# An adapter and ternary feed-forward kernel: host-turned weights and x, weight preparation in halves on four engines, first two tiles projected early

**Profile.** One profiled execution on the slowest core, in us unless ns is written; L12 is line 12 of the kernel. 1 busy time (PEld: TensorE's weight loads), 2 busy tenths in 40 slices (PEclk: granted clock), 3 DMA queues, 4 the chain that ended last, 5 costly groups with the idle time before them and its releaser, 6 DMA issues.

```text
span 106.6 us, 2732 instructions
## 1 busy us (share of the span) xinstructions
PE 92.5 (87%) x668; PEld 63.1 (59%) x669; DVE 88.9 (83%) x249; ACT 83.8 (79%) x153; POOL 83.9 (79%) x70
## 2 busy tenths in 40 slices
PE   4988698899977999999899989999999988775890
PEld 4965677756643665666465746556565644564860
DVE  1028379958999999999899999999999999999881
ACT  1324487375999999999999899989998989999600
POOL 3392393897999999999898989898898989968200
PEclk9999999999999999999999999999999999999999
DMA  0999993011141001322323140504131130311112
GB/s 8 181 322 334 394 410 123 6 49 50 48 101 52 0 6 49 102 69 79 106 51 110 37 127 20 148 12 136 48 99 57 42 98 0 98 53 45 55 52 98
DMA packets 11771, 10.34 MB, mean 97 GB/s; under 512 B 3058, under 2 KB 11378, under 8 KB 11762
## 3 DMA queue, kind: packets, MB, share of 16 engines
q1 hardware_dynamic: 11472, 10.10, 30.4%
q10 hardware_dynamic: 290, 0.14, 0.6%
HBM read 8.13 MB, written 2.10 MB: 96 GB/s over the span
## 4 chain that ended last, share of the span: by engine, by line
DVE 37%; issue 21%; PE 18%; ACT 8%; DMA 6%; DVEq 5%; SPq 2%; ACTq 0%
DVE z_max L497 12%; DMA gate_raw<-in_L_ffn_w_gate 6%; DVE y_max L443 4%; PE y_ps L757 4%; ACT relu L364 3%; DVE o_sb L558 3%; PE up_ps L732 3%; DVE q_t L543 2%; DVE o_scale L536 2%; PE o_ps L775 2%; ACT gate_rounded L307 2%; PE gate_ps L689 2%; PE up_ps L689 2%; DVE z_scale L512 2%; PE gate_ps L720 2%
## 5 line engine op out<-in xcount | busy, mean ns | idle before, releaser
L270 POOL TENSOR_TENSOR prod_g<-prod,g_all 128x1024 f32<-128x1024 f32 x16 | 37.9, 2367 | 1.7 <-DVE prod L483 0.6
L278 POOL TENSOR_TENSOR prod<-ru,relu 128x640 f32<-128x640 f32 x15 | 23.1, 1543 | 0.9 <-DVE ru L491 0.5
L775 PE MATMUL o_ps<-down_t,q_t 128*128 128x256 bf16 x120 | 15.7, 274 | 4.7 <-DVE q_t L543 3.3
L497 DVE TENSOR_REDUCE z_max<-prod_g 128x1 f32<-128x1024 f32 x16 | 19.4, 1212 | 0.0
L334 ACT ACTIVATE z_q<-prod_g,z_scale 128x1024 f32<-128x1024 f32 x15 | 17.3, 1152 | 2.2 <-DVE z_scale L512 2.2
L732 PE MATMUL up_ps<-up_t,q_t 128*128 128x512 bf16 x64 | 16.4, 378 | 2.2 <-DVE prod L483 2.2
L775 PEld LDWEIGHTS o_ps<-down_t,q_t 128*128 128x128 bf16 x120 | 10.6, 98 | 11.8 <-DVE q_t L543 6.2
L757 PE MATMUL y_ps<-w_eff,x_t 128*128 x64 | 17.3, 393 | 0.2 <-DVE w_eff L431 0.2
L372 ACT ACTIVATE squares<-prod 128x1024 bf16<-128x1024 f32 x16 | 17.0, 1063 | 0.2 <-DVE prod L483 0.2
L364 ACT ACTIVATE relu<-gate_ps 128x1024 f32<-128x1024 f32 x16 | 16.5, 1029 | 0.1
L720 PE MATMUL gate_ps<-gate_t,q_t 128*128 128x512 bf16 x64 | 16.4, 379 | 0.0
(11 more groups left out here) (86 smaller groups left out, 154.2 us busy)
## 6 DMA issues: line engine op xcount, KB each, us to landing
x_in<-in_x SPq DMA_DIRECT2D x16, 128.0 KB, 2.0
out<-o_sb SPq DMA_DIRECT2D x15, 128.0 KB, 1.7
x_res<-in_x SPq DMA_DIRECT2D x14, 128.0 KB, 2.1
gate_raw<-in_L_ffn_w_gate SPq DMA_DIRECT2D x1, 1024.0 KB, 5.9
up_raw<-in_L_ffn_w_up SPq DMA_DIRECT2D x1, 1024.0 KB, 8.1
down_raw<-in_L_ffn_w_down SPq DMA_DIRECT2D x1, 1024.0 KB, 9.0
g_all<-in_L_ffn_subln_weight SPq DMA_DIRECT2D x1, 512.0 KB, 9.8
w_raw<-in_L_cond_W SPq DMA_DIRECT2D x1, 256.0 KB, 4.1
```

Of the source, the lines that this page charges most:

```text
L270: nc.gpsimd.tensor_tensor(prod_g[j][:], prod[j][:], g_all[:], ALU.mult).then_inc(s_pg, 1)
L278: nc.gpsimd.tensor_tensor(prod[j][:, SQ:I], ru[j][:, SQ:I], relu[j][:, SQ:I], ALU.mult).then_inc(s_prodg, 1)
L497: nc.vector.tensor_reduce(z_max[j][:], prod_g[j][:], AX.X, ALU.max, apply_absolute_value=True).then_inc(s_zmax, 1)
L775: last = nc.tensor.matmul(ps, q2_t[j][:, b * P:(b + 1) * P], down_t[:, b, :], start=(b == 0), stop=(b == KI - 1))
```

**Old kernel.**

| what | value |
|---|---|
| time, median of 3 (lowest to highest) | 108.55 us (108.46 to 108.58) |
| the profiled execution: its time, its span | 108.38 us, 106.6 us |
| granted PE clock over the span | 1.00 |
| busy in 0 to 10 us | DVE 2.79, ACT 2.37, POOL 4.94 |
| busy in 10 to 20 us | DVE 7.26, ACT 6.97, POOL 5.75 |
| busy in 20 to 30 us | DVE 7.82, ACT 6.84, POOL 8.88 |
| busy in 43.18 to 48.00 us (4.82 us, one slot) | DVE 4.68, PE 4.56 |
| busy in 63.07 to 72.88 us (9.81 us, one turn of the loop) | DVE 9.48, ACT 9.29, PE 9.19, POOL 8.94 |
| gate_raw, 1 MB, from issue to landing | 5.9 us |

**Reference program.**

```python
# x: (16, 128, 256); one adapter index per tile of 128 rows; 8 adapters of rank 16
H = einsum('btd,od->bto', x, W)                       # W: 256 x 256
xa = einsum('btd,brd->btr', x, A[adapter_idx])
y = H + einsum('btr,bor->bto', xa, Bm[adapter_idx]) * scalings[adapter_idx]
def activation_quant(v):
    scale = 127.0 / clip(max(abs(v), axis=-1), 1e-5)
    return clip(round(v * scale), -128.0, 127.0) / scale
def weight_quant(w):                                  # ternary, one scale for each matrix
    scale = 1.0 / clip(mean(abs(w)), 1e-5)
    return clip(round(w * scale), -1.0, 1.0) / scale
def bit_linear(v, w):
    return activation_quant(v) @ weight_quant(w).T
gate, up = bit_linear(y, w_gate), bit_linear(y, w_up) # 256 -> 1024
a = up * square(relu(gate))
a = a * rsqrt(mean(square(a)) + 1e-6) * subln_weight
out = x + bit_linear(a, w_down)                       # 1024 -> 256
```

**Patch.**

- The host hands over x turned (beside x as it was, for the residual), W, A and B turned, and the three ternary matrices turned and cut in halves. The turns on PE, the copy of x by ACT, the copies out of PSUM and the loads of single x tiles go; x and the residual each come in a few long loads.
- Each ternary matrix is prepared in two halves of 128x1024. ACT sums and scales half 0, DVE sums half 1 and rounds half 0, POOL scales and rounds half 1, DVE clips both. For down, POOL rounds both halves.
- The effective weights are made by products over 32 rows (two adapters, of which one is masked out) in place of 128.
- Tiles 0 and 1 are projected from W and from their own adapter product, ahead of most effective weights.
- All slots are written out; the hardware loops go.

The diff, cut to its core (of the removed lines, few are shown; the pipeline's steps themselves differ only in their loop arguments, in that the turn of x and its copy are gone, and in the buffers of x and the residual):

```diff
+    X_PARTS = ((0, 2), (2, 4), (4, 8), (8, 16))
+    RES_PARTS = ((0, 4), (4, 10), (10, 16))
...
+        lora_ps = [gate_ps[:, 0:HALF], gate_ps[:, HALF:I], z_bank[:], up_ps[:, 0:HALF],
+                   up_ps[:, HALF:I], gate_ps[:, 0:HALF], gate_ps[:, HALF:I], z_bank[:]]
+        lora_of = [0, 2, 4, 6, 1, 3, 5, 7]
...
         @block.sync
+            load_x(0)
+            load_weights(0, 0, gate_wt)
+            load_weights(0, 1, gate_wt)
+            load_weights(1, 0, up_wt)
+            load_weights(1, 1, up_wt)
+            load_x(1)
+            load_weights(2, 0, down_wt)
+            load_weights(2, 1, down_wt)
             sp.dma_start(g_all[:], norm_w.rearrange("(o i) -> o i", o=1).broadcast_to((P, I))).then_inc(s_g, 16)
+            load_x(2)
+            load_residual(0)
+            load_x(3)
+            load_residual(1)
+            load_residual(2)
...
         @block.gpsimd
-            for n in range(NA):
-                nc.gpsimd.tensor_scalar(a_own[:, n, :], a_rows[:], s_own[:, n:n + 1], 1.0, ALU.mult, ALU.mult).then_inc(s_aown, 1)
-            scale_weights(0)
-            round_weights(0)
-            round_weights(1)
-            scale_weights(2)
-            round_weights(2)
+            scale_weights(0, 1)
+            round_weights(0, 1)
+            scale_weights(1, 1)
+            round_weights(1, 1)
+            scale_weights(2, 1)
+            round_weights(2, 1)
+            round_weights(2, 0)
...
+            for n in range(TILES + 1):
+                run(times_norm, n - 1)
+                if n < LAST:
+                    run(times_relu, n)
+                run(norm_root, n - 1)
...
         @block.scalar
             act.dma_start(s_all[:], lora_s.rearrange("(o n) -> o n", o=1).broadcast_to((P, NA))).then_inc(s_s, 16)
             act.dma_start(idx_sb[:], adapter_of.rearrange("(o b) -> o b", o=1)).then_inc(s_idx, 16)
+            act.dma_start(a_rows[:], lora_a).then_inc(s_a, 16)
+            act.dma_start(b_t[:], lora_bt).then_inc(s_b, 16)
+            act.dma_start(a_cols[:], lora_at).then_inc(s_ac, 16)
+            act.dma_start(w_t[:].rearrange("p (k d) -> p k d", k=KD), cond_wt).then_inc(s_w, 16)
+            act.wait_ge(s_idx, 16)
+
+            def keep_xa(t, j):
+
+                adapter = nc.scalar.value_load(idx_sb[0:1, t:t + 1], min_val=0, max_val=NA - 1)
+                if t == 0:
+                    act.wait_ge(s_sown, 1)
+                act.wait_ge(s_xa, t + 1)
+                nc.scalar.activation(xa_sb[t][:], xa_ps[t], ACT.Identity,
+                                     scale=s_own[:, bass.ds(adapter, 1)]).then_inc(s_xak, 1)
...
+            keep_xa(0, 0)
+            keep_xa(1, 1)
             sum_abs(0)
...
+            round_y(0, 0)
+            scale_weights(0)
+            keep_q1(0, 0)
+            sum_abs(1)
+            round_y(1, 1)
+            scale_weights(1)
+            sum_abs(2)
...
+                if n == 2:
+                    scale_weights(2)
...
         @block.vector
+            def round_weights(n, h):
+
+                dve.wait_ge(s_mul[n][h], 1)
+                nc.vector.tensor_scalar(ffn_near[n][h][:], ffn_raw[n][h][:], -MAGIC, None, ALU.add).then_inc(s_rnd[n][h], 1)
+
+            def clip(n, h, dst):
+
+                dve.wait_ge(s_rnd[n][h], 1)
+                nc.vector.tensor_scalar(dst, ffn_near[n][h][:], 1.0, -1.0, ALU.min, ALU.max).then_inc(s_clip[n], 1)
...
+            add_weights(0)
+            add_weights(1)
+            largest_y(0, 0)
+            step_y(0, 0)
+            inverse_step_y(0, 0)
+            sum_abs(0)
+            add_weights(5)
+            mean(0)
+            add_weights(6)
+            inverse_cube(0, 0)
+            round_weights(0, 0)
+            clip(0, 0, gate_t[0][:])
+            sum_abs(1)
+            clip(0, 1, gate_t[1][:])
+            largest_y(1, 1)
+            step_y(1, 1)
             mean(1)
+            inverse_step_y(1, 1)
+            add_weights(2)
+            inverse_cube(1, 1)
+            round_weights(1, 0)
+            clip(1, 0, up_t[0][:])
+            add_weights(3)
...
+            clip(1, 1, up_t[1][:])
...
+            add_weights(4)
+            add_weights(7)
+            sum_abs(2)
...
+            for n in range(2, TILES):
+                if n == 2:
+                    relu_times_up(0, 0)
+                    product_by_square(0, 0)
+                run(largest_y, n)
...
+                if n == 2:
                     mean(2)
...
+                if n == 3:
+                    clip(2, 1, down_t[1][:].rearrange("p b o -> p (b o)"))
+                    clip(2, 0, down_t[0][:].rearrange("p b o -> p (b o)"))
...
         @block.tensor
+            def lora(n):
+
+                g, e = lora_of[n] // 2, lora_of[n] % 2
+                pe.wait_ge(s_apar, e + 1)
+                if n == 4:
+                    pe.wait_ge(s_xak, 2)
+                if n >= 5:
+                    pe.wait_ge(s_weff, (1, 2, 5)[n - 5])
+                rows = slice(2 * R * g, 2 * R * (g + 1))
                 for k in range(KD):
+                    last = nc.tensor.matmul(lora_ps[n][:, k * D:(k + 1) * D], a_par[rows, e, k * P:(k + 1) * P], b_t[rows, :],
                                             start=True, stop=True)
                 last.then_inc(s_lora, 1)
+
+            def project_early(t):
+
+                pe.wait_ge(s_xak, t + 1)
+                if t == 0:
+                    pe.wait_ge(s_w, 16)
+                else:
+                    pe.wait_ge(s_yq, t)
+                for k in range(KD):
+                    nc.tensor.matmul(y_ps, x_t[:, t, k, :], w_t[:, k * D:(k + 1) * D], start=(k == 0), stop=False)
+                nc.tensor.matmul(y_ps, xa_sb[t][:], b_t[:], start=False, stop=True).then_inc(s_y, 1)
...
+            pe.wait_ge(s_x[0], 16)
+            pe.wait_ge(s_ac, 16)
+            times_a(0)
+            times_a(1)
+            pe.wait_ge(s_b, 16)
+            for n in range(4):
+                lora(n)
+            project_early(0)
+            for n in range(4, 7):
+                lora(n)
+            pe.wait_ge(s_ones, 1)
+            total(0)
             pe.wait_ge(s_identh, 1)
...
+            turn_q1(0, 0)
+            project_early(1)
+            gate(0, 0)
+            total(1)
+            lora(7)
+            turn_q1(1, 1)
+            adapter = nc.tensor.value_load(idx_sb[0:1, 2:3], min_val=0, max_val=NA - 1)
+            up(0, 0)
+            project(2, 0, adapter)
+            total(2)
```

More of the change, by code:

```diff
@@ L60, in pair, with part_of @@
             return [sb(f"{name}{n}", shape, dt) for n in range(2)]
+        def part_of(parts, t):
+            return next(n for n, (first, end) in enumerate(parts) if first <= t < end)
         ident = sb("ident", [P, P])
-        ident_b = sb("ident_b", [P, P], BF16)
         ident_h = sb("ident_h", [P, P], F16)
@@ L129, in adapter_ffn @@
[L129 to L138, removed]
+        tot_ps = o_bank[:, 0:3]
+        q_bank = pb("q_ps", [P, HALF])
+        q_ps = q_bank[:].bitcast(F16)[:, 0:D]
+        xa_ps = [q_bank[:, 0:P], up_ps[:, HALF:HALF + P]]
+        lora_ps = [gate_ps[:, 0:HALF], gate_ps[:, HALF:I], z_bank[:], up_ps[:, 0:HALF],
+                   up_ps[:, HALF:I], gate_ps[:, 0:HALF], gate_ps[:, HALF:I], z_bank[:]]
@@ new lines, in adapter_ffn @@
+        lora_of = [0, 2, 4, 6, 1, 3, 5, 7]
+        s_w, s_a, s_ac, s_b, s_s, s_idx, s_g = (
+            sem(n) for n in ("w_loaded", "a_loaded", "a_cols_loaded", "b_loaded", "s_loaded", "idx_loaded", "g_loaded"))
+        s_ffn = [[sem(f"{n}_loaded{h}") for h in range(2)] for n in ("gate", "up", "down")]
+        s_zero, s_ident, s_ones, s_half, s_identh = (
+            sem(n) for n in ("zeros", "ident_made", "ones_made", "half_made", "identh_made"))
+        s_sfrom, s_sown, s_spar, s_apar, s_lora, s_weff, s_xa, s_xak = (
+            sem(n) for n in ("s_from_made", "s_own_made", "s_par_made", "a_par_made", "lora_done", "w_eff_done",
+                             "x_times_a_done", "x_times_a_kept"))
@@ new lines, in adapter_ffn @@
+        s_abs_a, s_abs_v, s_tot, s_mean, s_winv, s_downc, s_mean3, s_floorc = (
+            sem(n) for n in ("abs_summed_by_scalar", "abs_summed_by_vector", "abs_total", "mean_done", "w_inv_done",
+                             "down_c_done", "mean3_inv_done", "floor_c_done"))
+        s_mul = [[sem(f"{n}_scaled{h}") for h in range(2)] for n in ("gate", "up", "down")]
+        s_rnd = [[sem(f"{n}_rounded{h}") for h in range(2)] for n in ("gate", "up", "down")]
+        s_clip = [sem(f"{n}_clipped") for n in ("gate", "up", "down")]
@@ L139, in adapter_ffn @@
+        s_x = [sem(f"x_t_loaded{n}") for n in range(len(X_PARTS))]
+        s_xres = [sem(f"x_res_loaded{n}") for n in range(len(RES_PARTS))]
+        s_y, s_ymax, s_ystep, s_yinv, s_yq, s_qturn, s_q1 = (
+            sem(n) for n in ("y_done", "y_max_done", "y_step_done", "y_inv_done", "y_rounded", "q1_turned", "q1_kept"))
```

(161 more changed lines are left out.)

594 lines of the change are left out of this document (217 added, 377 removed).

**After the run.** Slower: a run takes 17.6% more time than it did.

| | time, median (lowest to highest) | ratio to the kernel before, 95% interval | profiled execution: time, span |
|---|---|---|---|
| before | 108.56 us (108.46 to 108.70) | 1 | 108.38 us, 106.6 us |
| after | 128.04 us (127.79 to 128.34) | 1.1763 (1.1713 to 1.1812) | 128.25 us, 126.5 us |

What follows compares the result with a forecast made beforehand. DVE was taken to set the pace from the first z_max on, and the start to decide the rest: 5.3 + 0.5 - 1.1 = 4.7 us slower, taken as 3.9, giving 112.4 us, range 109.0 to 114.6.

Steps and rivals of the forecast that it cites:

- the forecast's full sum: Whole kernel: 5.3 us later first z_max, plus 0.5 for POOL's own work, less 1.1 for the loops: 4.7 us slower.
- loads might land sooner: Start of the kernel: sooner loads and overlapping waits, for which 3.9 us slower was taken in place of 4.7.
- y of tile 0 at about 10.5 us: Start: y of tile 0 comes far earlier, at about 10.5 us, since its loads are issued first.
- The mean of down after the first ru: Start: mean of down at about 28.5 us; POOL waits for it, first prod moves from 24.94 to about 31 us.
- The first slots: First two tiles: POOL's own work, the tighter bound there now, adds nearly 0.5 us.
- the clips get cheaper: DVE ahead of the first ru: clips get cheaper, while three sums of absolute values and two roundings come in.
- The steady slots: From the first z_max on: DVE, busy 4.68 of 4.82 us, sets the pace, so relieving PE and ACT shortens no slot.
- The loops: Slots written out: the loop's entry (0.43 us) and four turns (0.17 each) go, 1.1 us saved.

**Why the prediction was wrong.**

The prediction said 112.4 us, 109.0 to 114.6, and 128.04 us was measured. It had the direction, one of the mechanisms and a fifth of the size (3.8 of 19.5 us). The measured loss, 19.5 us by the medians and 19.1 by the ratio to the kernel before, comes from the start of the kernel. The largest cause is a small load that landed late: with the small adapter loads issued first the kernel was 7.0 us faster. Experiments took three causes away one after the other, and a remainder is left:

| taken away | us, from the ratios |
|---|---|
| small adapter loads late beside the large weight loads | 7.0 |
| mean of down late, POOL held by it | 5.3 |
| DVE's two clips of down, with what they delayed | 3.2 |
| not isolated | 3.6 |

The intervals of the ratios leave each of these open by about 0.8, 1.3, 1.3 and 0.6 us, in this order. Against the steps of the forecast, read in the profiled executions, y of tile 0 came 7.1 us late, the way from there to POOL's first prod took 2.2 us more and from there to the first z_max 0.5 less, the first slots took 5.5 more, and the slots behind them 0.8 more; with the 4.7 us of the forecast's full sum this is 19.8 of the 19.9 us by which the span grew. The prediction had also taken 0.8 us off that sum because loads might land sooner; no row bore that out, and the load that mattered landed later.

**The step that failed first: y of tile 0 at about 10.5 us.** The prediction reasoned that the loads of tile 0's y are issued first and so y comes far earlier than the 17.96 us of before. Only x was: the part of A that is multiplied with x came from a load of 128 KB that ACT issued fifth, at 2.65 us, when SP had issued 1.25 MB of x and gate and was issuing up, and it landed 8.4 us later. y was done at 17.62 us, hardly earlier than before the change. With this load and those of B and W moved to SP, ahead of the ternary weights and with nothing else changed, the same load was issued at 1.22 us and took 3.3 us, y was done at 10.05 us, which is where the prediction had it, and the kernel took 121.17 us, 7.0 us less. This is the main cause. Whether the place in the order did it or the issuing engine was not tested apart. The Trainium skill, DMA: Bandwidth & Descriptors, section Issuing engines are not separate DMA queues, says that DMAs of different engines run on the same 16 DMA engines and interleave whoever started them; the trace agrees, in that the small loads of ACT and the large ones of SP were under way together, with the DMA engines fully busy while that load was waited for (busy share 1.00, 360 GB/s from 2.65 to 11.08 us).

**A part of that delay was PE's clock.** The prediction took every PE duration from a kernel whose granted clock was 1.00 throughout. While PE waited from 5.25 to 11.2 us for the load it fell to the lower of its two levels: the adapter product steps stood 0.43 us apart, against 0.22 in the kernel in which unused transposes filled that wait. The profile of the changed kernel does not record this fall (it reads 1.00), but that of another kernel with the same start does: it reads 0.50 from 9 to 15 us, where PE idled from 5.24 to 11.96 us, and the steps stood 0.42 us apart. The kernel with the transposes took 126.05 us, 2.0 us less, in one run. With the loads early the transposes gained nothing (121.59 us in one run, against 121.17), so this half clock followed from the late load.

**The mean of down after the first ru: right.** The prediction said that POOL would wait for it and begin its first prod about 6 us later than before. POOL waited 7.70 us. From y of tile 0 to the first prod the prediction counted 20.5 us; 22.7 us were measured. With the sums, total and mean of down put ahead of the first up product, on top of the early loads, POOL had finished down before the first ru, and the time fell by another 5.3 us by the ratios (4.5 by the medians), to 116.65 us.

**The first slots: half a microsecond forecast, 6.0 measured.** From the first to the fourth z_max the kernel before took 13.04 us and the changed one 19.01. The prediction allowed 0.5 us, for POOL's own work. It missed that DVE's clips and POOL hold each other up. The changed kernel clips from SBUF into SBUF, where the kernel before clipped from PSUM, unhindered in the middle of POOL's prod_g:

```profile
26.42 0.69 DVE L425 TENSOR_SCALAR down_t<-o_ps 128x1024 bf16<-128x1024 bf16 x1 [0.42 <-PE o_ps L804]
26.57 2.38 POOL L270 TENSOR_TENSOR prod_g<-prod,g_all 128x1024 f32<-128x1024 f32 x1
27.03 0.68 DVE L425 TENSOR_SCALAR down_t<-z_ps 128x1024 bf16<-128x1024 bf16 x1
```

In the changed kernel the two clips took 1.56 and 1.75 us while POOL multiplied, and 0.42 each for up while POOL idled. With the clips of down left out the changed kernel took 123.39 us, 5.1 us less, and with them left out on top of the two other repairs 112.52 us, 3.2 us less. These gains hold more than the hold-up: the clips' own work, 0.84 us, and slow stretches of PE behind them. With both other repairs the clips took 2.44 us, and PE, after it had idled 3.06 us, ran the next up and projection in 1.86 and 1.84 us; with the clips left out these took 1.02 and 1.08 us. From the first to the fourth z_max 18.17 us were left with the loads early, 16.79 with the mean early too, and 12.93 with the clips left out as well, no more than before the change. The Trainium skill, SBUF — State Buffer, section Who interferes with whom, says that a DVE instruction in a two-port mode, which tensor_scalar can enter, and a GpSimd instruction exclude each other on a shared port pair: the one issued first keeps it for its whole length. By this rule each clip ends shortly after the POOL instruction it met; the trace agrees: POOL's instructions ended at 48.64 and 50.32 us, the clips at 48.9 and 50.6. z_max, a reduction that also reads and writes SBUF, was not held up: 1.22 us at 44.34, beside POOL's prod. The prediction's remark that the clips get cheaper held only where POOL was idle.

**The steady slots: right.** The prediction said that taking the turn of x from PE and the copy from ACT shortens no slot. A slot takes 4.82 us after (63.35 to 68.17) and took 4.82 before (43.18 to 48.00), with DVE's program unchanged.

**The loops: 1.1 us forecast, 0.3 seen.** The prediction charged 0.43 us to the entry of the loop and 0.17 to each of four turns. From the fourth to the last z_max the kernel before took 55.43 us and the changed one 55.17. Nine slots in the middle gained 0.6 us, the end gave 0.4 back. One of the written-out slots still takes 5.17 us (87.43 to 92.60), with 0.34 us of idle DVE that ended on nothing the profile shows. So the 5.25 us slot of before, the supposed entry, need not be the loop's.

**What is left.** With all three repairs 3.6 us remain, and they lie ahead of the first z_max, which in the profiled executions comes at 35.00 us against 30.14 (the slots behind it win about 0.5 us back). The first gate, the first up and the third projection take 1.86, 1.87 and 1.91 us, against 1.02 to 1.08 at the full clock, and DVE still waits for some of them; DVE also does more ahead of the first ru than before (three sums, two roundings), and three of its instructions there (the first clips of gate and up, the rounding of up) take 0.6 to 0.8 us longer beside POOL than their like. No run took these apart, and how the 3.6 us divide between them stays open.

**What to carry to other kernels.**

An input that is small and needed first goes ahead of the large ones on the queue, in the order in which the compute needs it, and all inputs of the first instruction count, not the most obvious one. When the work of a start is spread over more engines, write down for every engine what the next one waits for: here an idle POOL stood 7.70 us behind a mean that, in another order of the same work, was there 9 us sooner (21.5 against 30.4 us). A clip or rounding on DVE from SBUF into SBUF belongs where GpSimd is idle, or should read PSUM if its input is there anyway: here it took 0.42 us beside an idle POOL, up to 1.75 beside a busy one, and 0.69 out of PSUM beside a busy one.

**What the runs showed of the hardware that was not expected.**

- The row of the granted clock does not show every slow stretch. From 13 to 17 us of the changed kernel it reads 1.00, while a projection took 1.92 us, and 1.13 with PE kept busy; in the profile of the kernel without the clips of down, whose start is the same, it reads 0.50 from 9 to 15 us.
- Filling only some of PE's waits bought little: with 213 unused transposes set into six waits the mean granted clock rose from 0.917 to 0.956, and the first up still took 1.86 us, after PE had idled 0.92, 1.19 and 0.74 us between the products and transposes ahead of it.
- The instruction that starts second pays. DVE's rounding of gate began at 21.88 us and took 0.69 us, and POOL's, begun at 21.97, took 1.50. For up POOL began first, at 28.37, and took 1.05 us, and DVE's, begun at 28.70, took 1.26.
- POOL's products pay too: its prod beside the clips of down took 1.72 us where others took 1.53 to 1.56.
